# Edge matmuls in front of the sums: a reordered step of a graph layer on one core

### Which function is being tuned?

```python
ea = edge_attr @ W_edge.T + b_edge            # 106250 edges x 96
h = relu(layernorm(x))                        # 6250 nodes x 96
msg = relu(h[src] + ea)
aggr = segment_sum(msg, dst, num_segments=6250)   # dst is sorted
y = relu(((1.0 + eps) * h + aggr) @ W1.T + b1)
out = x + y @ W2.T + b2
```

### What does the change do?

PE's step c now does the edge matmuls of batch c+1 and then the sums of batch c-1. The last two batches (LATE, LAST) are no longer split: the added rows stay in float32 in `gathered`, ScalarE applies the ReLU there, and PE sums them with a float32 `select` straight into the form that is added to `acc`, into PSUM banks of the edge matmuls. The tail of ten edges is treated in the same way. SyncE waits for the stored table of `h` before it issues the loads of `dst`, of the tail and of the second batch's edges.

```diff
@@ sync
+            sp.wait_ge(table_stored, 16 * len(spread) * len(TABLE_PARTS))
             sp.dma_start(dst_by_row[:], dst_rows).then_inc(dst_rows_in, 16)
             sp.dma_start(dst_all[:], dst_tiles).then_inc(dst_in, 16)
@@ scalar
-            for c in range(BATCHES):
+            for c in range(LATE):
...
+            for c in (LATE, LAST):
+                act.wait_ge(added, adds_to[c + 1])
+                rows = gathered[c % SLOTS][:, 0:tiles_of[c] * D]
+                nc.scalar.activation(rows, rows, ACT.Relu).then_inc(late_relu_done, 1)
@@ tensor
+            def sum_rows(c):
                 for s in range(SIDES):
+                    tail = c == LAST and s == SIDES - 1
+                    for t in range(side[c]):
+                        tile = s * side[c] + t
+                        mm = pe.matmul(late_sums(c, s), gathered[c % SLOTS][:, tile * D:(tile + 1) * D],
+                                       late_select[c][:, tile, :], start=(t == 0), stop=(t == side[c] - 1 and not tail))
...
             for c in range(BATCHES):
                 if 0 <= c - BASE_FROM < BASES:
                     turn_base(c - BASE_FROM)
-                if c >= 1:
-                    sum_windows(c - 1)
-                if c + 1 < BATCHES:
-                    if c == 0:
-                        pe.wait_ge(ones_copied, 1)
-                    edge_features(c + 1)
-                if c == LATE:
+                if c == LAST:
                     turned_window = pe.snap(window)
                     pe.wait_ge(sums_made, turned_window)
                     pe.wait_ge(acc_summed, turned_window)
                     turn_sums().then_inc(agg_done, 1)
                     pe.reg_add(window, window, 1)
-            sum_windows(LAST)
+                    sum_late_windows(LATE)
+                if c + 1 < BATCHES:
+                    if c == 0:
+                        pe.wait_ge(ones_copied, 1)
+                    edge_features(c + 1)
+                if 1 <= c < LAST:
+                    sum_windows(c - 1)
+            sum_late_windows(LAST)
@@ vector
+            def make_late_select(c):
+                tiles = tiles_of[c] + (c == LAST)
+                nc.vector.tensor_tensor(
+                    late_select[c][:], iota_ps.unsqueeze(1).broadcast_to((128, tiles, WINDOW)),
+                    dst_rel[:, first_tile[c]:first_tile[c] + tiles].unsqueeze(2).broadcast_to((128, tiles, WINDOW)),
+                    ALU.is_equal).then_inc(late_selected[c], 1)
...
+            make_late_select(LATE)
+            make_late_select(LAST)
             end_bounds, late_bounds, last_bounds = (load_bounds(c) for c in (END, LATE, LAST))
+            add_rows(LATE)
             sum_windows(END, *end_bounds)
-            add_rows(LATE)
+            add_rows(LAST)
             add_turned()
-            take_high(LATE)
-            add_rows(LAST)
-            take_middle(LATE)
-            take_high(LAST)
-            take_middle(LAST)
-            sum_late_windows(*late_bounds)
-            sum_last_windows(*last_bounds)
+            sum_late_windows(LATE, *late_bounds)
+            sum_late_windows(LAST, *last_bounds)
```

More of the change, by code:

```diff
@@ L148, in gnn_layer @@
         select = [sb(f"select{b}", [128, MOST, WINDOW], BF16) for b in range(2)]
+        late_select = {c: sb(f"late_select{c}", [128, tiles_of[c] + (c == LAST), WINDOW]) for c in (LATE, LAST)}
         sums = sb("sums", [WINDOW, SIDES, D])
@@ L151, in gnn_layer @@
         tail_gathered = sb("tail_gathered", [TAIL, D])
-        tail_parts = sb("tail_parts", [TAIL, SPLIT, D], BF16)
         dst_by_row = sb("dst_by_row", [BOUND_ROWS, dst_rows.shape[1]], I32)
@@ L195, in gnn_layer @@
         tail_added = sem("tail_added")
[L196 to L199, removed]
+        tail_relu_done = sem("tail_relu_done")
+        late_relu_done = sem("late_relu_done")
+        late_selected = {c: sem(f"late_selected{c}") for c in (LATE, LAST)}
         edge_begun = sem("edge_begun")
@@ L264, in in_parts, with late_sums @@
             return parts[:, k0:k1, n, :]
-        def last_of(s):
-            return edge_ps[0][0:D, s * BANK:s * BANK + WINDOW]
+        def late_sums(c, s):
+            return edge_ps[SPARE if c == LAST else 0][0:D, s * BANK:s * BANK + WINDOW]
         def turned_of(s):
@@ L434, in _ @@
                     act.wait_ge(tail_added, 1)
-                    nc.scalar.activation(tail_parts[:, 0, :], tail_ps, ACT.Relu).then_inc(tail_high_made, 1)
-                    act.wait_ge(tail_rest_made, 1)
-                    nc.scalar.copy(tail_parts[:, 1, :], tail_ps).then_inc(tail_middle_made, 1)
+                    nc.scalar.activation(tail_gathered[:], tail_gathered[:], ACT.Relu).then_inc(tail_relu_done, 1)
+            for c in (LATE, LAST):
+                act.wait_ge(added, adds_to[c + 1])
+                rows = gathered[c % SLOTS][:, 0:tiles_of[c] * D]
+                nc.scalar.activation(rows, rows, ACT.Relu).then_inc(late_relu_done, 1)
             act.wait_ge(hidden_ones_set, 1)
@@ L499, in _ @@
             selects = pe.alloc_register("pe_selects")
-            free = pe.alloc_register("pe_free")
-            pe.reg_mov(free, 1)
+            late = {c: pe.alloc_register(f"pe_late{c}") for c in (LATE, LAST)}
+            for c in (LATE, LAST):
+                pe.reg_mov(late[c], 1)
             def turn_sums():
@@ L512, in sum_windows @@
                 pe.wait_ge(low_made, adds_to[c + 1])
-                if c == LAST:
-                    pe.wait_ge(tail_low_made, 1)
                 pe.reg_mov(selects, begun)
@@ L519, in sum_windows, with sum_late_windows @@
                     this_window = pe.snap(window)
-                    free_window = pe.snap(free) if c == LAST else this_window
                     pe.wait_ge(select_made, pe.snap(selects))
[L522 to L532, removed]
-                    if c == LATE:
-                        pe.reg_mov(free, window)
-                    pe.reg_add(window, window, 1)
-                    if c == LAST:
-                        pe.reg_mov(free, window)
-                    pe.reg_add(selects, window, int(c < LATE))
+                    pe.wait_ge(acc_summed, this_window)
+                    pe.wait_ge(sums_made, this_window)
+                    turn_sums()
+                    sum_parts(c).then_inc(agg_done, 1)
+                    pe.reg_add(window, window, 1)
+                    pe.reg_add(selects, window, 1)
+            def sum_late_windows(c):
+                span = pe.value_load(bounds_i[0:1, 2 * BOUND_ROWS + c:2 * BOUND_ROWS + c + 1], min_val=0, max_val=N - 1)
+                pe.wait_ge(late_relu_done, c - LATE + 1)
+                if c == LAST:
+                    pe.wait_ge(tail_relu_done, 1)
+                with pe.Fori(0, span + 1, WINDOW):
+                    this_select = pe.snap(late[c])
+                    pe.wait_ge(late_selected[c], this_select)
+                    sum_rows(c).then_inc(late_summed, 1)
+                    pe.reg_add(window, window, 1)
+                    pe.reg_add(late[c], late[c], 1)
             def sum_parts(c):
@@ L546, in sum_parts @@
                 return mm
-            def sum_last():
+            def sum_rows(c):
                 for s in range(SIDES):
[L550 to L556, removed]
+                    tail = c == LAST and s == SIDES - 1
[3 more added lines that the diff above has]
+                                       late_select[c][:, tile, :], start=(t == 0), stop=(t == side[c] - 1 and not tail))
                     if tail:
-                        for n in range(SPLIT):
-                            mm = pe.matmul(last_of(s), tail_parts[:, n, :], select[LAST % 2][0:TAIL, tiles_of[LAST], :],
-                                           start=False, stop=(n == SPLIT - 1))
+                        mm = pe.matmul(late_sums(c, s), tail_gathered[:], late_select[c][0:TAIL, tiles_of[c], :],
+                                       start=False, stop=True)
                 return mm
@@ L577, in _ @@
                     pe.reg_add(window, window, 1)
-            sum_windows(LAST)
+                    sum_late_windows(LATE)
[6 more added lines that the diff above has]
+            sum_late_windows(LAST)
             all_summed = pe.snap(window)
             all_selects = pe.snap(selects)
+            all_late = {c: pe.snap(late[c]) for c in (LATE, LAST)}
             def hidden_sums(c):
@@ L593, in _ @@
             pe.wait_ge(select_made, all_selects)
+            for c in (LATE, LAST):
+                pe.wait_ge(late_selected[c], all_late[c])
             for c in range(BLOCKS):
@@ L779, in sum_windows @@
                 tiles = tiles_of[c]
-                ahead = min(c + 2, LAST)
+                ahead = c + 2 if c + 2 < LATE else c
                 step = first_tile[ahead] - at
-                widest = max(tiles, tiles_of[ahead] + (ahead == LAST))
+                widest = max(tiles, tiles_of[ahead])
                 with dve.Fori(0, span + 1, WINDOW) as done:
```

(27 more changed lines are left out.)

### Where does the old version spend its time?

The page is one execution under the profiler, slowest core; times in us unless marked ns, Lnnn a source line. Parts: engine busy times, 40 slices in busy tenths (PEclk is TensorE's granted clock), DMA queues, the critical chain, the costliest instruction groups (busy, mean ns, idle before and its releaser), DMA issues.

```text
span 1244.6 us, 9124 instructions
## 1 busy us (share of the span) xinstructions
PE 620.6 (50%) x2783; PEld 508.3 (41%) x2783; DVE 520.3 (42%) x663; ACT 194.7 (16%) x236; POOL 787.8 (63%) x838
## 2 busy tenths in 40 slices
PE   2225554555545444555445545455544555454548
PEld 2214443343433334444344434444433444444436
DVE  6825344444333333444443333333444333333462
ACT  6102111111111111111111111111111111111114
POOL 6656666666666666666666666666666666666620
PEclk9998666566666665656656555555565555655658
DMA  8422222222222322233323333322223232233202
GB/s 217 119 56 70 65 64 68 67 73 68 67 75 66 81 69 65 73 74 75 82 75 78 80 76 91 74 63 66 67 68 76 66 75 67 69 82 84 55 16 78
DMA packets 51183, 93.30 MB, mean 75 GB/s; under 512 B 17722, under 2 KB 20443, under 8 KB 51136
## 3 DMA queue, kind: packets, MB, share of 16 engines
q1 hardware_dynamic: 24390, 51.63, 15.2%
q0 software_dynamic: 26592, 40.85, 14.8%
q10 hardware_dynamic: 154, 0.24, 0.1%
HBM read 87.85 MB, written 4.80 MB: 74 GB/s over the span
## 4 chain that ended last, share of the span: by engine, by line
another core or an unknown queue 53%; DVE 23%; issue 11%; DVEq 8%; PE 3%; DMA 1%; ACT 0%; SPq 0%
DVE edge_ps L865 7%; DVE edge_ps L875 5%; DVE msg_parts L889 4%; DVEq L768 3%; DVE acc L759 2%; DVEq L770 2%; DVE acc L860 1%; PE edge_ps L601 1%; DVEq L762 1%; PE edge_ps L462 1%; DVE select L705 1%; DVE stats L639 1%; DVEq L795 1%; DMA dst_by_row<-dst_rows_dram 1%
## 5 line engine op out<-in xcount | busy, mean ns | idle before, releaser
L354 POOL DMA_INDIRECT gathered<-h_table,src_all x810 | 766.3, 946 | 393.1 <-issue 234.5
L462 PE MATMUL edge_ps<-w_edge,edge_in 97*128 97x96 f32 x1660 | 394.1, 390 | 520.7 <-issue 482.3
L462 PEld LDWEIGHTS edge_ps<-w_edge,edge_in 97*128 97x128 f32 x1660 | 356.8, 300 | 559.9 <-issue 523.3
L787 DVE TENSOR_REDUCE sums<-agg_ps 128x192 f32<-128x576 f32 x41 | 31.1, 757 | 575.2 <-remote 544.3
L426 ACT ACTIVATE msg_parts<-edge_ps 128x960 bf16<-128x960 f32 (+2 forms) x85 | 80.7, 952 | 988.8 <-DVE edge_ps L875 808.4
L544 PE MATMUL agg_ps<-msg_parts,select 128*128 128x288 bf16 x826 | 173.0, 388 | 24.0 <-issue 15.9
L544 PEld LDWEIGHTS agg_ps<-msg_parts,select 128*128 128x128 bf16 x826 | 111.1, 135 | 81.6 <-issue 28.1
L705 DVE TENSOR_TENSOR select<-const_ps,dst_rel 128x2560 bf16<-128x2560 f32 (+3 forms) x45 | 123.2, 2738 | 28.8 <-issue 28.7
L875 DVE TENSOR_TENSOR edge_ps<-edge_ps,gathered 128x960 f32<-128x960 f32 (+2 forms) x85 | 92.6, 1135 | 74.9 <-remote 69.8
L865 DVE SCALAR_TENSOR_TENSOR edge_ps<-edge_ps,msg_parts 128x960 f32<-128x960 f32 (+2 forms) x85 | 92.9, 1138 | 0.7 <-ACT msg_parts L426 0.4
L889 DVE TENSOR_TENSOR msg_parts<-edge_ps,msg_parts 128x960 bf16<-128x960 f32 (+2 forms) x85 | 92.5, 1130 | 1.4 <-ACT msg_parts L431 1.1
(11 more groups left out here) (74 smaller groups left out, 126.7 us busy)
## 6 DMA issues: line engine op xcount, KB each, us to landing
edge_in<-edge_t_dram SPq DMA_DIRECT2D x165, 240.0 KB
gathered<-h_table,src_all POOLq DMA_INDIRECT x810
x_all<-x_dram SPq DMA_DIRECT2D x5, 420.0 KB
h_all<-x_dram SPq DMA_DIRECT2D x10, 210.0 KB
out_dram<-h_all SPq DMA_DIRECT2D x10, 210.0 KB
h_table<-h_all SPq DMA_DIRECT2D x3, 420.0 KB
h_table<-h_all SPq DMA_DIRECT2D x1, 630.0 KB
dst_by_row<-dst_rows_dram SPq DMA_DIRECT2D x1, 480.0 KB, 7.5
```

The costliest lines, as they stand in the source:

```text
L354: nc.gpsimd.indirect_dma_start(out=gathered[c % SLOTS][:, at:at + D], out_offset=None, in_=table, in_offset=bass.IndirectOffsetOnAxis(ap=s ...
L462: mm = pe.matmul(edge_bank(c, g)[:, (k - k0) * D:(k - k0 + 1) * D], edge_in[c % SLOTS][:, k * EDGE_TILE:(k + 1) * EDGE_TILE], w_edge[:], s ...
```

### What were the times without the change?

| | |
|---|---|
| Time, median of 3 runs | 1247.13 us (1246.47 to 1247.76) |
| Profiled execution: its time, its span | 1246.69 us, 1244.6 us |
| PE busy (matmul, weight load) | 620.6 us, 508.3 us |
| VectorE, ScalarE, GpSimd busy | 520.3, 194.7, 787.8 us |
| Gathers, 810 from the table of h | 766.3 us busy, 946 ns each, 393.1 us idle before them |
| Granted TensorE clock | 0.634 of full speed |

### Faster or slower?

New time over old: 1.3415, so slower.

The changed kernel takes 1672.63 us (median of 8 runs, 1669.50 to 1679.45) against 1247.61 us before: a ratio of 1.3415, with a 95% interval of 1.3394 to 1.3436. The execution that was profiled took 1692.46 us, 1.2% above that median.

The account below looks back on a forecast made before the run. One chain through PE and VectorE bounds each batch: 5.7 + 21.2 + 4.9 + 5.7 = 37.5 us, 8.9 more than 28.6, over some 38 batches about 340 us. Likeliest 1585 us, range 1100 to 1640.

Parts of the forecast that it names:

- the end of the sums: On PE: sums recorded from 586.55 for 4.61 us complete only when VectorE's reduction starts at 610.63, about 21.2 us from 589.43.
- four terms: One batch's chain through PE and VectorE: edge matmuls 5.7, sums 21.2, reduction to addition 4.9, addition to edge matmuls 5.7: 37.5 us.
- the term of the edge matmuls: On PE: edge matmuls complete in about 5.7 us, from the gather released at 612.29 to the addition at 618.01.
- a full queue: On PE: the reading of why work completes after its records, edge matmuls in about 5.7 us, sums in about 21.2.
- the shorter end and the later loads: End without two batches' splitting gives back a few us; later loads cost about as much at the start.
- The strongest case for the other side: Sums slow only through their surroundings: at 4.61 us the chain is 20.9 us, gathers never pause, about 1100 us; faster 0.42.

### Why the forecast had the right side but too short a time

Forecast were 1585 us in a range of 1100 to 1640, slower with a chance of 0.55; measured are 1672.63 us.

**The main cause.** The new order puts VectorE's work behind the sums of PE instead of beside them. With PE's order alone put back and all else of the change kept, the kernel took 1237.64 us instead of 1672.63: the order costs 435 us. In the new order VectorE reduces the sums of batch c-1 before it adds the rows of batch c+1, and PE does these sums behind the edge matmuls of batch c+1, so that edge matmuls, sums, reduction and splitting follow one another, 39.6 us in all. In the old order a step was PE's sums and edge matmuls alone: 21.2 us from the addition to the reduction (589.43 to 610.63) and 7.4 to the next addition (610.63 to 618.01) are the whole 28.6, and VectorE's 10.5 us, from reduction to addition and from there to the next edge matmuls, ran beside them.

**Read rightly: PE's records end before its work does.** The forecast took the start of VectorE's reduction, not the recorded end of the matmuls, for the end of the sums, some 21 us after the edge matmuls of the batch instead of 4.6. The changed kernel shows the same: from the transposes ahead of them to the reduction it is 20.5 us, with 3.87 us recorded for the sums.

**Read rightly: which four terms form the chain.** Forecast were edge matmuls 5.7, sums 21.2, reduction to addition 4.9, addition to edge matmuls 5.7, together 37.5 us. Measured are 8.6, 20.5, 4.8 and 5.7, together 39.6.

**Where it failed: the term of the edge matmuls.** The forecast took 5.7 us from the old trace, from the gather that they release (612.29) to the next addition (618.01). It measured 8.6. That gather is released only after the first of the edge matmuls; the reduction of the sums ahead of them starts at 610.63, 1.7 us before, so on the forecast's own rows they take 7.4. Its two terms for PE, 21.2 and 5.7, add up to 26.9 us, where the old step is 28.6; that sum would have shown the gap. That leaves 1.2 us: in the new order PE takes up all 40 edge matmuls when VectorE has freed their PSUM, and their record says 8.82 us. Why they took less behind the sums in the old order, no run shows. The 2.1 us that the step was too short, 38 times over, are 80 of the 88 us between the forecast and the measured time. The range ended at 1640 and should have allowed for the error of each of the four terms.

**Its reason for the late sums was not the cause, and that their size carried over is partly luck.** The forecast read the late ends as a full queue. A queue can tell how records run ahead of the work, but not why the work is late: with one gather in five, in the same order, the sums were not late at all. That the 21.2 us of the old order became 20.5 in the new one fits the place of the sums in a stream of gathers, which is nearly the same in both: they start 5.7 us after its first gather in the old order (612.29 to 618.01) and 7.6 us after it in the new one (787.83 to 795.45).

**A second, small miss: the rest of the change.** The forecast let the shorter end and the later loads cancel. With only PE's order put back the kernel was 9.7 us faster than before; from the last gather to the end it takes 41.3 us instead of 49.2.

**The strongest case for the other side** was that the sums are slow only because of what surrounds them, which would have made the time about 1100 us. Its first half is true: with one gather in five, the other rows left out, the same sums took 4.8 us with their transposes instead of 20.5, the step fell to 23.9 us and the time to 1082.87 us. But the change leaves the gathers where they were: a batch's 20 gathers start with its predecessor's first edge matmul, and the sums now come right behind those edge matmuls, 8 us into the stream. The forecast named the condition and had no row that told whether it would be met.

**Why the sums are late.** In the changed kernel the reduction starts 28.1, 22.6 and 14.2 us after the first of 20, 16 and 10 gathers, 1.41 us for each, while gathers start every 1.25 us. With two memsets behind each gather, so that they started every 1.585 us, the reduction began 0.04 us after the recorded end of the sums, in the middle of the stream, and the kernel took 1388.66 us, with more work for GpSimd and 284 us less. With one memset, at 1.33 us, it took 1488.66 us; in every second batch the sums were held, in one such step until 56.45 us after the first of 40 gathers, 1.41 us for each again. With 64 rows in a gather instead of 128, every 1.20 us, the reduction still came 28.1 us after the first of 20, and the kernel took 1700.3 us. These runs show that gathers which follow each other too fast make the sums late. That something serves a gather in 1.41 us whatever its rows, falls behind when they come faster, and lets PE complete little until the backlog is served, is the reading that fits them. What that something is stays open. It is not a backlog in the moving of the rows: in the step at 787.83 the DMA packets of the first gather start 1.64 us behind it, those of the twentieth 1.63 us behind it (811.55 to 813.18), and the last of them ends at 813.70, 2.2 us before the reduction.

The old kernel keeps the same time. These are the first gathers of its last four batches, each behind the pause of GpSimd; from one line to the next it is a batch of 20, of 16 and of 10 gathers (timeline of the kernel before):

```profile
1124.76 0.95 POOL L354 DMA_INDIRECT gathered<-h_table,src_all  x1 [3.76 <-remote]
...
1153.23 0.95 POOL L354 DMA_INDIRECT gathered<-h_table,src_all  x1 [3.75 <-remote]
...
1176.17 0.95 POOL L354 DMA_INDIRECT gathered<-h_table,src_all  x1 [3.23 <-remote]
...
1190.69 0.94 POOL L354 DMA_INDIRECT gathered<-h_table,src_all  x1 [2.31 <-remote]
```

Its steps are 28.5, 22.9 and 14.5 us, 1.42 to 1.45 for each gather. So the old step was already little more than the time in which its gathers are served (20 times 1.41 is 28.2), and the next stream began at once; in the new order the next stream begins 11.5 us after that time (39.6 less 28.1), since VectorE's work comes between. No run spaced the gathers out in the old order.

### What carries over to other kernels?

When the order of work on one engine is to be changed, write down the chain of one whole step through all engines, and take each term from the start of the instruction that consumes a result, not from the recorded end of the matmuls that make it. Add the terms up for the old order first: they must give the old step, and what is missing is a term read too short (here 1.7 us of 28.6). Work of another engine that runs beside an operation that completes late is free only as long as the order lets it run there: here that was worth 435 us. And where matmuls complete late while GpSimd gathers, space the gathers out in one run: 0.335 us more for each made this order faster by 284 us, though at 1388.66 us it stayed slower than the old order.

### What did the runs show of the hardware that was not expected?

- Indirect gathers that start 1.25 us apart held PE here. Twenty sum matmuls that are done 0.04 us after their recorded end beside gathers 1.585 us apart are done 16.2 us after it beside gathers 1.25 us apart. VectorE and ScalarE were not seen to be held: in the old kernel VectorE's addition and splitting ran within the same streams of gathers at 1.1 us an instruction.
- The Trainium skill, in "SBUF — State Buffer" under "Who interferes with whom", says of SBUF's ports that "PE and ACT never wait on anyone." As a rule for planning it does not hold here for PE, whose matmuls ended 16 us later or earlier with the spacing of the gathers. Whether a port of SBUF is what they wait for, no run here shows.
- While PE is held, its records come at multiples of about 0.70 us: 690.56, 692.68, 694.07 in the kernel with one memset, 2.12 and 1.39 us apart. That is half of 1.41. The kernel before shows such distances too: 2.80, 2.10 and 0.70 us between the edge matmuls recorded at 605.71, 608.51, 610.61 and 611.31. They mark a held stretch in these traces, though the records alone do not say by what.
